# A decoder layer with sparse experts: expert weights split in the projection stage, eight expert numbers in one load, output products of 256 columns

### What does this kernel compute?

```python
logits = xf @ gate_w
top_w, top_idx = jax.lax.top_k(logits, TOP_K)            # TOP_K = 2 of E = 8
top_w = jax.nn.softmax(top_w.astype(jnp.float32), axis=-1).astype(x.dtype)
combine = jnp.zeros((t, e), x.dtype).at[jnp.arange(t)[:, None], top_idx].add(top_w)
h = jax.nn.gelu(jnp.einsum('td,edf->tef', xf, w1) + b1, approximate=False)   # d = 128, f = 512
y = jnp.einsum('tef,efd->ted', h, w2) + b2
out = jnp.einsum('ted,te->td', y, combine)
```

### Which lines change?

The float32 expert weights are fetched in the load stage. In the projection stage VectorE splits one expert in each of the loop's 8 turns (scaled by 64), and SyncE stores the halves to DRAM; cross attention fetches the halves instead of the raw weights. The splitting in the expert stage is gone from ScalarE, VectorE and GpSimd. TensorE loads eight expert numbers at once. The high half of the hidden values multiplies the high and low halves of w2 side by side, in one matmul of 256 columns; VectorE adds the two halves of the output in a second step, and the division by the scale moves into the tokens' shares. The block tags of the sort become float32.

```diff
+    def fetch_raw_experts(self, sp, w):
         for n in range(4):
             at = slice(n * E // 4, (n + 1) * E // 4)
+            sp.dma_start(self.expert_raw[:, at, 0], w["L0_ffn_w1"][at].rearrange("e p f -> p e f")).then_inc(self.expert_fetched, 16)
+            for e in range(n * E // 4, (n + 1) * E // 4):
+                sp.dma_start(self.expert_raw[:, e, 1].rearrange("p (c d) -> p c d", c=FT),
+                             w["L0_ffn_w2"][e].rearrange("(c p) d -> p c d", p=P)).then_inc(self.expert_fetched, 16)
+    def split_expert(self, nc, dve, step, e):
...
+        step(nc.vector.tensor_scalar(one(half, 0), one(raw, 0), EW_SCALE, None, ALU.mult))
+        step(nc.vector.tensor_scalar(pair[:, 0], chunks(one(raw, 1)), EW_SCALE, None, ALU.mult))
+        step.settle()
+        step(nc.vector.scalar_tensor_tensor(out=one(half, 1), in0=one(raw, 0), scalar=EW_SCALE, in1=one(half, 0),
+                                            op0=ALU.mult, op1=ALU.subtract))
+        nc.vector.scalar_tensor_tensor(out=pair[:, 1], in0=chunks(one(raw, 1)), scalar=EW_SCALE, in1=pair[:, 0],
+                                       op0=ALU.mult, op1=ALU.subtract).then_inc(self.expert_split, 1)
+    def store_split_experts(self, sp):
+        for e in range(E):
+            sp.wait_ge(self.expert_split, e + 1)
+            sp.dma_start(self.expert_store.ap()[:, e], self.expert_half[:, e]).then_inc(self.expert_stored, 16)
+        sp.wait_ge(self.expert_stored, 16 * E)
+    def fetch_split_experts(self, sp):
+        for n in range(4):
+            at = slice(n * E // 4, (n + 1) * E // 4)
+            sp.dma_start(self.expert_w[:, at], self.expert_store.ap()[:, at]).then_inc(self.split_fetched, 16)
@@ load
             g.store_fir_taps(sp)
+            g.fetch_raw_experts(sp, w)
             sp.wait_ge(x_loaded, 64)
             sp.wait_ge(g.fir_stored, 16)
@@ project, VectorE
-            with dve.Fori(0, B // 2) as b:
+            dve.wait_ge(g.expert_fetched, 16 * (4 + E))
+            with step.loop(B // 2, 3) as b:
+                g.split_expert(nc, dve, step, b)
                 for k in range(4):
                     dve.wait_ge(squared, b * 4 + k + 1)
@@ cross_attention, SyncE
-            sp.wait_ge(w_low, 5)
-            sp.wait_ge(bias_added, 4)
-            g.fetch_expert_weights(sp, w)
+            g.fetch_split_experts(sp)
@@ sparse_experts
-        in_block = sb("fin_block", [P, 2, CHUNK, BLOCKS], F16)
+        in_block = sb("fin_block", [P, 2, CHUNK, BLOCKS], F32)
...
-            pool.wait_ge(g.expert_fetched, 16 * 8)
-            for n in range(4):
-                pool.wait_ge(w2_high, n + 1)
-                nc.gpsimd.tensor_scalar(w2[:, quarter(n)], w2[:, quarter(n)], WS, None, ALU.mult).then_inc(w2_scaled, 1)
-                pool.wait_ge(w2_scaled, n + 1)
-                nc.gpsimd.tensor_tensor(w2h[:, 1, quarter(n)], w2[:, quarter(n)], w2h[:, 0, quarter(n)],
-                                        ALU.subtract).then_inc(w2_low, 1)
...
-            act.wait_ge(g.expert_fetched, 16 * 8)
-            for n in range(4):
-                nc.scalar.activation(w2h[:, 0, quarter(n)], w2[:, quarter(n)], ACT.Copy, scale=WS).then_inc(w2_high, 1)
-            for n in range(4):
-                nc.scalar.activation(w1h[:, 0, quarter(n)], w1[:, quarter(n)], ACT.Copy, scale=WS).then_inc(w1_high, 1)
...
-            for n in range(4):
-                dve.wait_ge(w1_high, n + 1)
-                nc.vector.scalar_tensor_tensor(out=flat(w1h[:, 1, quarter(n)]), in0=flat(w1[:, quarter(n)]), scalar=WS,
-                                               in1=flat(w1h[:, 0, quarter(n)]), op0=ALU.mult,
-                                               op1=ALU.subtract).then_inc(w1_low, 1)
...
-            step(nc.vector.tensor_scalar(max1[:], max2[:], 1.0, None, ALU.add))
+            step(nc.vector.tensor_scalar(max1[:], max2[:], 1.0, WS, ALU.add, ALU.mult))
...
-                nc.vector.tensor_scalar(ys[:, b % YBUF], py[b % 2][:, 0:D], 1 / WS, None, ALU.mult).then_inc(y_copied, 1)
+                nc.vector.tensor_copy(ys[:, b % YBUF], py[b % 2][:, 0:D]).then_inc(ys_half, 1)
+                dve.wait_ge(ys_half, b + 1)
+                nc.vector.tensor_tensor(ys[:, b % YBUF], ys[:, b % YBUF], py[b % 2][:, D:2 * D], ALU.add).then_inc(y_copied, 1)
...
-                nc.tensor.matmul(out, one_hot[:, at].rearrange("p e n -> p (e n)"), b2h[:], start=True, stop=False)
+                w2 = g.expert_w[:, at, 2:4].rearrange("p e a f -> p (e a f)")
                 for c in range(FT):
-                    of = lambda a: w2h[:, a, at, c].rearrange("p e d -> p (e d)")
-                    last = product3(out, (h16[:, b % HBUF, 0, c], h16[:, b % HBUF, 1, c]), (of(0), of(1)),
-                                    False, c == FT - 1, pe=nc.tensor)
-                last.then_inc(y_ready, 1)
-
-            expert = lambda b: pe.value_load(expert_int[0:1, b:b + 1], min_val=0, max_val=E - 1)
-            pe.wait_ge(w1_low, 4)
-            pe.wait_ge(w2_low, 4)
+                    nc.tensor.matmul(py[b % 2][:, 0:2 * D], h16[:, b % HBUF, 0, c], w2[:, 2 * c * D:2 * c * D + 2 * D],
+                                     start=c == 0, stop=False, skip_group_check=True)
+                    nc.tensor.matmul(out, h16[:, b % HBUF, 1, c], w2[:, 2 * c * D:2 * c * D + D],
+                                     start=False, stop=False, skip_group_check=True)
+                nc.tensor.matmul(out, one_hot[:, at].rearrange("p e n -> p (e n)"), b2h[:], start=False, stop=True,
+                                 skip_group_check=True).then_inc(y_ready, 1)
+
+            experts_from = lambda b: nc.values_load_multi_w_load_instructions(
+                expert_int[0:1, b:min(b + TABLE, BLOCKS)], engines=[mybir.EngineType.PE], min_val=0, max_val=E - 1,
+                skip_runtime_bounds_check_because="it counts the first blocks at or before b, of E, less one")[1]
+            pe.wait_ge(g.split_fetched, 64)
...
             for b in range(LEAD):
-                held.append(expert(b))
+                if b % TABLE == 0:
+                    held.extend(experts_from(b))
                 flip(b)
...
                 if b + LEAD < BLOCKS:
-                    held.append(expert(b + LEAD))
+                    if (b + LEAD) % TABLE == 0:
+                        held.extend(experts_from(b + LEAD))
                     flip(b + LEAD)
```

More of the change, by code:

```diff
@@ L33 @@
 W_SCALE = 1024.0
+EW_SCALE = 64.0
 V_SCALE = 64.0
@@ L100, in __init__ @@
         self.cross_fetched, self.expert_fetched = sem("cross_fetched"), sem("expert_fetched")
+        self.expert_split, self.expert_stored, self.split_fetched = sem("expert_split"), sem("expert_stored"), sem("split_fetched")
         self.semaphores = []
@@ L172, in fetch_cross_weights, with hold_raw_experts @@
         sp.dma_start(bo, w["L0_xattn_b_out"].partition_broadcast(P)).then_inc(self.cross_fetched, 16)
[L174 to L180, removed]
+    def hold_raw_experts(self, nc, ctx):
+        sb = lambda n, s, d: ctx.enter_context(nc.sbuf_tensor(n, s, d))
+        self.expert_raw = sb("expert_raw", [P, E, 2, F], F32)
+        self.expert_half = sb("expert_half", [P, E, 4, F], F16)
+        self.expert_store = nc.dram_tensor("expert_halves", (P, E, 4, F), F16, kind="Internal")
@@ L181, in fetch_expert_weights @@
+    def fetch_raw_experts(self, sp, w):
         for n in range(4):
             at = slice(n * E // 4, (n + 1) * E // 4)
-            sp.dma_start(w1[:, at], w["L0_ffn_w1"][at].rearrange("e p f -> p e f")).then_inc(self.expert_fetched, 16)
-            sp.dma_start(w2[:, at], w["L0_ffn_w2"][at].rearrange("e (c p) d -> p e c d", p=P)
-                         ).then_inc(self.expert_fetched, 16)
+            sp.dma_start(self.expert_raw[:, at, 0], w["L0_ffn_w1"][at].rearrange("e p f -> p e f")).then_inc(self.expert_fetched, 16)
+            for e in range(n * E // 4, (n + 1) * E // 4):
+                sp.dma_start(self.expert_raw[:, e, 1].rearrange("p (c d) -> p c d", c=FT),
+                             w["L0_ffn_w2"][e].rearrange("(c p) d -> p c d", p=P)).then_inc(self.expert_fetched, 16)
@@ new lines, in split_expert @@
+    def split_expert(self, nc, dve, step, e):
+        raw, half = self.expert_raw, self.expert_half
+        one = lambda x, n: x[:, bass.ds(e, 1), n].rearrange("p e f -> p (e f)")
+        pair = half[:, bass.ds(e, 1), 2:4].rearrange("p e a f -> p (e a f)").rearrange("p (c a d) -> p a c d", c=FT, a=2)
+        chunks = lambda x: x.rearrange("p (c d) -> p c d", c=FT)
+        step(nc.vector.tensor_scalar(one(half, 0), one(raw, 0), EW_SCALE, None, ALU.mult))
[5 more added lines that the diff above has]
+                                       op0=ALU.mult, op1=ALU.subtract).then_inc(self.expert_split, 1)
@@ new lines, in store_split_experts, with hold_experts @@
+    def store_split_experts(self, sp):
[3 more added lines that the diff above has]
+        sp.wait_ge(self.expert_stored, 16 * E)
+    def hold_experts(self, nc, ctx):
```

(34 more changed lines are left out.)

### Where does the old version spend its time?

The page is one execution under the profiler, slowest core; times in us unless marked ns, Lnnn a source line. Parts: engine busy times, 40 slices in busy tenths (PEclk is TensorE's granted clock), DMA queues, the critical chain, the costliest instruction groups (busy, mean ns, idle before and its releaser), DMA issues. The chain is left out here.

```text
span 1361.8 us, 31800 instructions
## 1 busy us (share of the span) xinstructions
PE 853.0 (63%) x11302; PEld 630.6 (46%) x11302; DVE 881.7 (65%) x1815; ACT 571.6 (42%) x1078; POOL 504.5 (37%) x461
## 2 busy tenths in 40 slices
PE   1796660155653699768104767787884368888881
PEld 1454550144543366457103545555564356666661
DVE  4325769879986645633688579989898753333334
ACT  2465430065766633244213434434447123333333
POOL 0123437812000122335670312222229555656651
PEclk9997555578975699879557689999895569999996
DMA  3000000022201476320000400000000101111117
GB/s 79 0 0 1 0 1 0 0 96 81 105 28 47 155 234 221 98 67 0 1 0 0 117 8 0 0 0 0 0 0 14 50 28 41 42 42 43 42 39 195
DMA packets 61861, 63.87 MB, mean 47 GB/s; under 512 B 6936, under 2 KB 52016, under 8 KB 61792
## 3 DMA queue, kind: packets, MB, share of 16 engines
q1 hardware_dynamic: 57248, 53.59, 12.5%
q0 software_dynamic: 4544, 9.32, 2.3%
HBM read 39.16 MB, written 9.05 MB: 35 GB/s over the span
## 5 line engine op out<-in xcount | busy, mean ns | idle before, releaser
L1715 POOL TENSOR_TENSOR xes<-xes,xrs 128x1024 f32<-128x1024 f32 x33 | 62.7, 1901 | 191.7 <-DVE xrs L1800 191.7
L2147 ACT ACTIVATE fh<-ff 128x512 f32<-128x512 f32 x71 | 42.4, 597 | 148.2 <-PE ff L78 148.2
L2103 POOL DMA_INDIRECT ff_y<-fys,fto_row x71 | 70.7, 996 | 75.0 <-DVE fys L2312 71.5
L2312 DVE TENSOR_SCALAR fys<-ff 128x128 f32<-128x128 f32 x71 | 20.7, 292 | 108.7 <-PE ff L78 108.7
L1752 ACT ACTIVATE xpt<-xturned 128x1024 f16<-128x1024 f32 x32 | 32.7, 1023 | 122.1 <-PE xturned L1893 122.1
L2090 POOL DMA_INDIRECT fxg<-ff_rows,ffrom_row x71 | 68.9, 970 | 25.7 <-issue 21.3
L1893 PE MATMUL xturned<-ident,xes 128*128 128x128 f32 x256 | 37.1, 291 | 51.5 <-POOL xes L1715 51.5
L76 PE MATMUL ff<-fxb,fw1h 128*128 128x128 f16 x284 | 65.5, 231 | 0.1
L78 PE MATMUL ff<-fxb,fw1h 128*128 128x128 f16 x284 | 65.5, 231 | 0.0
L2385 PE MATMUL ff<-fone_hot,fb1h 128*128 x284 | 63.9, 225 | 0.3
L77 PE MATMUL ff<-fxb,fw1h 128*128 128x128 f16 x284 | 63.2, 223 | 0.0
(11 more groups left out here) (482 smaller groups left out, 3753.1 us busy)
## 6 DMA issues: line engine op xcount, KB each, us to landing
toep<-fir_rows SPq DMA_DIRECT2D x32, 646.0 KB, 3.9
s_vb<-vb SPq DMA_DIRECT2D x16, 256.0 KB, 2.3
s_ak<-ak SPq DMA_DIRECT2D x16, 256.0 KB, 2.3
wide_ak<-arena SPq DMA_DIRECT2D x16, 256.0 KB, 2.3
arena<-in_L_ffn_w SPq DMA_DIRECT2D x8, 512.0 KB, 7.9
arena<-ff_y SPq DMA_DIRECT2D x8, 512.0 KB, 7.2
x_tok<-in_x SPq DMA_DIRECT2D x4, 512.0 KB, 6.1
s_tt<-tt SPq DMA_DIRECT2D x16, 128.0 KB, 2.0
```

The costliest lines, as they stand in the source:

```text
L1715: nc.gpsimd.tensor_tensor(p, p, rs[:, k].unsqueeze(2).to_broadcast([P, XH, SKV]), ALU.mult).then_inc(p_ready, 1)
L2103: nc.gpsimd.indirect_dma_start(y_store.ap(), bass.IndirectOffsetOnAxis(to_row[:, b:b + 1], axis=0), ys[:, b % YBUF], None).then_inc(scatte ...
L2147: nc.scalar.activation(h32[:, b % 2].rearrange("p c n -> p (c n)"), ph[b % HBUF][:], ACT.Gelu, scale=1 / WS).then_inc(gelu_ready, 1)
```

### What were the times without the change?

| what | busy us, share of the span |
|---|---|
| TensorE matmul (PE) | 853.0 (63%) |
| VectorE (DVE) | 881.7 (65%) |
| ScalarE (ACT) | 571.6 (42%) |
| GpSimd (POOL) | 504.5 (37%) |
| gather of the rows, L2090 on POOL, 71 times | 68.9, mean 970 ns |
| scatter of the results, L2103 on POOL, 71 times | 70.7, mean 996 ns |
| copy of the block's output, L2312 on DVE, 71 times | 20.7, mean 292 ns |
| second float16 half of the hidden values, L2298 on DVE, 71 times | 48.5, mean 682 ns |

### What did the forecast say?

The prediction took TensorE to bound the loop over the 71 expert blocks, with GpSimd the next limit. Its sum was 1365 - 35 (loop) - 5 (splitting) - 4 (tags) + 7 (fetches) = 1328 us, between 1308 and 1345.

### What happened to the run time?

Run time went down by 2.7%.

The changed kernel takes 1328.33 us, the median of 4 runs (1326.97 to 1329.47), beside 1364.8 us before (median of 4): a ratio of 0.973, 95% interval 0.9713 to 0.9747. The prediction was 1328 us. The profiled execution took 1327.3 us, its span is 1325.2 us.

A forecast was written before the change was run, and what follows sets the result against it.

The forecast's parts named there:

- TensorE bounds the loop before: Loop over the 71 expert blocks: TensorE sets the pace, 3.24 us a block, about 230 us in all.
- The 0.50 us gap before the transpose is the load of a number: TensorE in each block: loading eight expert numbers together leaves perhaps a quarter of the gap, 0.37 us saved a block.
- The output products save 0.15 to 0.2 us: TensorE in each block: 13 matmuls in 1.02 us become nine, same columns, four weight loads fewer; 0.15 to 0.2 us saved.
- GpSimd needs 2.55 us a block and is the next limit: Expert loop: gather 0.97 us, issue 0.30 us and a like scatter make about 2.55 us; TensorE's 2.7 us block only just fits.
- the loop's gain at 35 us: Loop over the expert blocks: about 0.5 us less a block, times 71, 35 us in all.
- VectorE's second pass over the output hides: Expert loop: VectorE's second pass over the output hides behind both TensorE and GpSimd.
- The splitting on ScalarE leaves the chain for 5 us: Ahead of the loop: ScalarE's four splits, 3.89 us together, leave the chain while VectorE's statistics stay; 5 us saved.
- The tags in float32 save 4 us: Block tags ahead of the loop: float32 shortens the alternation of VectorE and GpSimd, whose step is 4.07 us; 4 us saved.
- The fetches delay the load stage by 7 us: Load stage: twelve fetches issued before it ends, where four of tokens took 4.09 us, delay it by about 7 us.
- the splitting fits into VectorE's idle time in the projection: Projection stage: TensorE sets the pace there, so the weight splitting fits into VectorE's idle time.

### Why was the prediction right in the sum and wrong in some of its terms?

The main cause of the gain is TensorE's shorter block. Before, TensorE set the pace of the loop at 3.25 us a block (median distance of transposes). The change takes out most of the time in which it loads expert numbers and a third of the time of the output products. With the gather taken off GpSimd (SyncE fetched fixed rows in its place), TensorE's own pace shows: 2.21 us a block and 1301.0 us in all. With the gather in place the loop stops at GpSimd's 2.57 us (median from scatter to scatter; mean 2.65), which makes 188.2 us for the loop against 232.2 and 1328.3 us for the kernel.

- **TensorE bounds the loop before: right.** GpSimd waited 64.4 us for results there, and 3.7 us after the change; TensorE's transposes waited for no rows before the change, and 13.7 us for them after it.
- **The 0.50 us gap before the transpose is the load of a number: right, the saving too small.** 0.37 us saved a block was forecast, with a quarter of the gap left. With one number loaded for each block the kernel took 1341.6 us, 13.3 us more, and a block 2.83 us. That is 0.62 us over TensorE's own 2.21. A load of eight lengthens its block by about as much (2.69 to 2.82 us against 2.21 with the gather taken off GpSimd), so eight blocks pay for one load, and about 0.55 us a block is saved on TensorE. Part of this is the range check, 0.17 us behind each load of one number, which the load of eight leaves out.
- **The output products save 0.15 to 0.2 us: too small.** The starts of the matmuls went from 0.98 us to 0.67 us a block (medians). With the products of 128 columns put back the kernel took 1338.2 us, 9.8 us more, and a block 2.69 us (median), 0.48 over TensorE's own; the starts of its products make 0.42 of that (1.09 us against 0.67). The forecast counted the four weight loads that go, at 0.04 to 0.05 us each. A chunk of 384 columns took 0.22 us as three matmuls before the change (0.25 us with them put back), from its first start to the next chunk's, and takes 0.17 us as two.
- **GpSimd needs 2.55 us a block and is the next limit: right, but the forecast kept TensorE at 2.7 us and so above it.** TensorE falls to 2.2 us, and GpSimd becomes the limit. This is the step that put the loop's gain at 35 us where it was 44. The two sizes add up: 2.21, 0.62 and 0.48 make 3.31 us, beside 3.25 measured before the change. That VectorE's second pass over the output hides was right: GpSimd waits for results only 3.7 us.
- **The splitting on ScalarE leaves the chain for 5 us: right.** The shift against the kernel before falls from 12.5 us at the start of the expert stage to 7.4 us at the first transpose. With the weights split late the stretch between the two takes 79.2 us, as before the change (79.1), and 74.1 with the early split.
- **The tags in float32 save 4 us: wrong, they save nothing.** VectorE's step is 3.2 us and GpSimd's 4.06 us in either type. The prediction gave no reason for the gain.
- **The fetches delay the load stage by 7 us: right,** 7.95 us. That the splitting fits into VectorE's idle time in the projection was right too: the shift is 8.50 us at the end of that stage.
- **Left out: 4.5 us between the load stage and the expert stage.** The shift grows from 7.95 to 12.46 us there. With the weights split late it is gone (the expert stage starts at 1024.25 us, against 1024.04 before), so it comes with the early split. About 3 us of it are TensorE's clock, by the traces. In the gate stage the granted clock is 0.50 (1.2 GHz) for 3.2 us where the kernel before has 1.00 (2.4 GHz) at the same place, and the shift grows there from 9.4 to 10.7 us. In the prologue of cross attention 48 matmuls start within 2.48 us before the change, at 1.00 until the last two, and within 4.10 us after it: the first twelve start 0.056 us apart, then the clock falls from 1.00 to 0.50 and the starts lie 0.107 us apart. Those first twelve keep their 0.056 us while the halves are fetched and all transfers together move 426 GB/s, so the transfer does not slow the matmuls. In every kernel with the early split the 48 take 4.0 to 4.2 us; with the weights split late they take 2.50 us, and the clock is 1.00 at both places. Why the clock falls there with the early split, and where the other 1.5 us arise, stays open.

So a loop gain that was 9 us too small met 4 us of tags that did not come and 5.4 us of costs that were not in the sum, and the total hit. That these errors cancel to within 1 us is luck. The early split by itself is a loss: with the weights split late, as before the change, the kernel took 1321.2 us, 7.2 us less. The change is faster for its two edits to TensorE's loop.

### What carries over to other kernels?

When the engine that sets the pace of a loop is made faster, compute the pace of the next engine from its durations and its issue gaps, and forecast the loop by the larger of the two; here the gain was cut at 2.57 us where TensorE alone would have reached 2.21. Work that is moved out of a stage must be free where it lands: here twelve fetches ahead of the end of a stage cost 8 us, more than the 5 us that taking the splitting off the chain brought. A total that agrees with the forecast says little about its terms, so compare them stage by stage.

### What did the runs show of the hardware?

- TensorE's load of one expert number into a register takes 0.30 us, and a register operation and an assert behind it 0.17 us more (medians, with one number loaded for each block); a load of eight takes 0.60 us and has neither behind it. A block with a load is longer by 0.62 us for one number, and for eight by 0.5 to 0.6 us (with the gather taken off GpSimd) or 0.7 us (with the products of 128 columns). The last load, of seven numbers, takes 1.19 us in the changed kernel and 1.07 us with the gather taken off GpSimd; the reason was not tried.
- A scatter's instruction on GpSimd takes 0.99 us where VectorE's subtraction of the hidden halves is not under way at its start or ends within 0.13 us (between 1115 and 1270 us all 48 scatters before the change, 39 of 57 after it). It takes 1.27 us where 0.41 us of the subtraction are left on average (17 after the change), 1.26 us with 0.40 us left (52 of 53 with one number loaded for each block), and 1.35 us with 0.51 us left (60 of 69 with the gather taken off GpSimd). So a scatter that starts under the subtraction lasts 0.84 to 0.86 us plus what is left of it, whichever kernel it is in. One after the change and six with the gather taken off, which begin within 0.03 us of the subtraction's start, are not longer (0.96 to 0.99 us). The Trainium skill, SBUF — State Buffer, section "SBUF: two separate sides", says: "The shared pair is an **exclusive lock**, not a bandwidth split". By that page of the Trainium skill a VectorE operation with two SBUF inputs that starts first holds it against a GpSimd operation that reads SBUF. The rows agree in kind: the subtraction has two SBUF inputs, and the scatter is longer by most of what is left of it.
- The tags' comparison on VectorE takes 1.34 us while GpSimd is idle and 3.2 us beside GpSimd's 4.06 us operation, with float16 or float32 written. The same section of the Trainium skill's page, SBUF — State Buffer, puts VectorE's lock down to the number of SBUF inputs or the mode, and the comparison has two SBUF inputs either way; the rows agree, as the type changed neither time.
